# Cosine attention by tiles of 128 tokens: twelve heads a turn, row sums from ones columns, roots of two tiles at once

## The diff under test

The phase now works by turns of one tile with all twelve heads, fully unrolled: 41 turns, of which an inner one touches tiles at nine lags. The input is read from `big` directly, which gets a 97th row of ones, set at the start of the MLP phase before it. The scores use K of 32 rows in three row groups and a two-head key mask that GpSimd multiplies out of the transposed keys. The row sums come from two ones columns beside the values, so the output of the mixing is by token; it is divided on VectorE and transposed on TensorE. The reciprocal root is a first guess with other constants and two steps, 11 small operations on GpSimd, done for two tiles at once; the scaling of q and k moves from VectorE to GpSimd. The diff, cut to its core:

```diff
-    L_S, L_V, L_VCOPY = (10, 6, 9)
-    L_SUM, L_T, L_PV = L_S + 1, L_S + 3, L_S + 4
...
+    L_N, L_P, L_Q, L_K, L_S, L_V, L_T, L_PV, L_O = 1, 2, 3, 4, 5, 6, 6, 7, 8
+    TURNS = NT + L_O + 1
+    VRING = 2
+    QRING = 4
+    STEPS = 11
...
+        ps_s = mem.ps("ps_s", (P, PAIRS, 512))
+        ps_t = mem.ps("ps_t", (P, 2, 512))
+        ps_x = mem.ps("ps_x")
+        ps_k = mem.ps("ps_k")
         ps_o = mem.ps("ps_o")
...
+                def project_qk(i, n):
+                    wait(pe, qk_copied, n)
+                    wait(pe, v_even, done_by(i, L_V))
+                    wait(pe, v_odd, done_by(i, L_V))
+                    layer(pe, ps_x[:, 0:2 * DIM], [big[0:HALF, 0, columns(n)], big[0:HALF + 1, 1, columns(n)]],
+                          [qkv_w[0:HALF, 0, 0:2 * DIM], qkv_w[0:HALF + 1, 1, 0:2 * DIM]]).then_inc(qk_mm, 1)
+                def project_values(i, n):
+                    wait(pe, qk_copied, done_by(i - 1, 0))
+                    wait(pe, v_even, n)
+                    wait(pe, v_odd, n)
+                    for a in range(2):
+                        for c in range(2):
+                            rows = HALF + c
+                            for odd in range(2):
+                                c0 = 2 * DIM + odd * HALF
+                                last = pe.matmul(ps_x[span(odd, SEQ), span(a, HALF)], big[0:rows, c, n * P + a * SEQ:n * P + (a + 1) * SEQ],
+                                                 qkv_w[0:rows, c, c0:c0 + HALF], start=(c == 0), stop=(c == 1))
+                    last.then_inc(v_mm, 1)
+                def turn_qk(i, n):
+                    pe.wait_ge(qkn_ready, n + 1)
+                    wait(pe, ot_ready, done_by(i - 1, L_O))
+                    wait(pe, qkt_ready, n)
+                    for m in range(4):
+                        last = pe.transpose(ps_k[0:HALF, span(m, P)], qkn[:, n % 2, span(m, HALF)], w["ident"][:, :])
+                    last.then_inc(qkt_mm, 1)
+                def scores(n):
+                    pe.wait_ge(masked, n + 1)
+                    pe.wait_ge(qkt_ready, n + 1)
+                    wait(pe, shift_done, n)
+                    for c in range(2):
+                        for a in range(2):
+                            for b in range(PAIRS):
+                                rows = span(b, 2 * HD)
+                                last = pe.matmul(ps_s[span(a, SEQ), b, span(c, P)], qkT[rows, n % 2, c, span(a, SEQ)],
+                                                 kmask[rows, n % 2, c, :, span(a, SEQ)], start=True, stop=True)
+                    last.then_inc(scored, 1)
+                def transposes(n):
+                    pe.wait_ge(exped, n + 1)
+                    wait(pe, pt_ready, n)
+                    for c in range(2):
+                        for b in range(PAIRS):
+                            last = pe.transpose(ps_t[:, c, span(b, P)],
+                                                probs[:, n % 2, b, 2 * c:2 * c + 2, :].rearrange("p h k -> p (h k)"), w["ident"][:, :])
+                    last.then_inc(turned, 1)
+                def mix(n):
+                    pe.wait_ge(pt_ready, n + 1)
+                    pe.wait_ge(v_even, n + 1)
+                    pe.wait_ge(v_odd, n + 1)
+                    wait(pe, o_done, n)
+                    for c in range(2):
+                        for b in range(PAIRS):
+                            pair = PAIRS * c + b
+                            for a in range(2):
+                                last = pe.matmul(ps_o[span(a, SEQ), pair * (SUMS + 2):(pair + 1) * (SUMS + 2)],
+                                                 probsT[:, n % 2, c, b, span(a, SEQ)], vblk[:, n % VRING, a, pair, :],
+                                                 start=True, stop=True)
+                    last.then_inc(mixed, 1)
+                def turn_o(i, n):
+                    pe.wait_ge(o_done, n + 1)
+                    wait(pe, qkt_ready, done_by(i, L_K))
+                    wait(pe, ot_ready, n)
+                    for c in range(2):
+                        last = pe.transpose(ps_k[0:HALF, span(c, P)], o[:, n % 2, span(c, HALF)], w["ident"][:, :])
+                    last.then_inc(ot_mm, 1)
...
+                for i in range(TURNS):
+                    if tile(i, L_K) is not None:
+                        turn_qk(i, tile(i, L_K))
+                    if tile(i, L_V) is not None:
+                        project_values(i, tile(i, L_V))
+                    if tile(i, L_S) is not None:
+                        scores(tile(i, L_S))
+                    if tile(i, L_PV) is not None:
+                        mix(tile(i, L_PV))
+                    if tile(i, L_O) is not None:
+                        turn_o(i, tile(i, L_O))
+                    if tile(i, 0) is not None:
+                        project_qk(i, tile(i, 0))
+                    if tile(i, L_T) is not None:
+                        transposes(tile(i, L_T))
...
+                act.activation(scale_exp[:, :], scale_min[:, :], ACT.Exp).then_inc(gain_set, 1)
+                act.wait_ge(ones_set, 2)
+                for i in range(TURNS):
+                    n = tile(i, L_PV)
+                    if n is not None:
+                        act.wait_ge(turned, n + 1)
+                        act.activation(probsT[:, n % 2, :, :, :].rearrange("p c b q -> p c (b q)"), ps_t[:, :, 0:PAIRS * P],
+                    n = tile(i, L_K)
+                    if n is not None:
+                        act.wait_ge(qkt_mm, n + 1)
+                        wait(act, scored, n - 1)
+                        act.activation(qkT[:, n % 2, :, :].rearrange("p m t -> p (m t)"), ps_k[0:HALF, :], ACT.Copy).then_inc(qkt_ready, 1)
+                    n = tile(i, L_V)
+                    if n is not None:
+                        act.wait_ge(v_mm, n + 1)
+                        wait(act, mixed, n - VRING + 1)
+                        act.activation(vblk[span(0, SEQ), n % VRING, :, :, span(0, HD)],
+                                       ps_x[span(0, SEQ), 0:DIM].rearrange("p (a b d) -> p a b d", a=2, d=HD),
+                                       ACT.Copy).then_inc(v_even, 1)
+                    n = tile(i, L_T)
+                    if n is not None:
+                        act.wait_ge(shift_done, n + 1)
+                        wait(act, turned, n - 1)
+                        act.activation(probs[:, n % 2, :, :, :], shifted[:, n % 2, :, :, :], ACT.Exp).then_inc(exped, 1)
+                    n = tile(i, L_O)
+                    if n is not None:
+                        act.wait_ge(ot_mm, n + 1)
+                        act.activation(big[0:HALF, :, columns(n)], ps_k[0:HALF, 0:2 * P].rearrange("p (c t) -> p c t", c=2),
+                                       ACT.Copy).then_inc(ot_ready, 1)
+                    n = tile(i, L_N)
+                    if n is not None:
+                        act.wait_ge(qk_copied, n + 1)
+                        wait(act, norm_summed, n - 1)
+                        act.activation(square[:, n % 2, :], qk[:, n % QRING, :], ACT.Square).then_inc(squared, 1)
+                    n = tile(i, 0)
+                    if n is not None:
+                        act.wait_ge(qk_mm, n + 1)
+                        wait(act, qkn_ready, n - QRING + 1)
+                        act.activation(qk[:, n % QRING, :], ps_x[:, 0:2 * DIM], ACT.Copy).then_inc(qk_copied, 1)
...
+                def first_step(m):
+                    done = STEPS * m
+                    pool.wait_ge(guessed, m + 1)
+                    pool.wait_ge(floored, m + 1)
+                    pool.tensor_tensor(root_a[:, :, :], guess[:, m % 2, :, :], guess[:, m % 2, :, :], ALU.mult).then_inc(step_done, 1)
+                    pool.wait_ge(step_done, done + 1)
+                    pool.tensor_tensor(root_b[:, :, :], root_a[:, :, :], floor2[:, m % 2, :, :], ALU.mult).then_inc(step_done, 1)
+                    pool.wait_ge(step_done, done + 2)
+                    pool.tensor_tensor(root_a[:, :, :], first_c[:, :, :], root_b[:, :, :], ALU.subtract).then_inc(step_done, 1)
+                    pool.wait_ge(step_done, done + 3)
+                    pool.tensor_tensor(root[:, :, :], root_a[:, :, :], guess[:, m % 2, :, :], ALU.mult).then_inc(step_done, 1)
+                def second_step(m):
+                    done = STEPS * m + 4
+                    pool.wait_ge(step_done, done)
+                    pool.tensor_tensor(root_a[:, :, :], root[:, :, :], root[:, :, :], ALU.mult).then_inc(step_done, 1)
+                    pool.wait_ge(step_done, done + 1)
+                    pool.tensor_tensor(root_b[:, :, :], root_a[:, :, :], floor2[:, m % 2, :, :], ALU.mult).then_inc(step_done, 1)
+                    pool.wait_ge(step_done, done + 2)
+                    pool.tensor_tensor(root_a[:, :, :], root_b[:, :, :], second_c[:, :, :], ALU.add).then_inc(step_done, 1)
+                    pool.wait_ge(step_done, done + 3)
```

(272 more changed lines are left out.)

114 lines of the change are left out of this document (3 added, 111 removed).

## What the kernel has to compute

```python
H = 12
qkv = x @ in_proj_weight.T + in_proj_bias
q, k, v = jnp.split(qkv, 3, axis=-1)          # heads of 16 features
attn = jnp.einsum('nhld,nhmd->nhlm', _normalize(q), _normalize(k))
ls = jnp.exp(jnp.minimum(logit_scale, LOGIT_SCALE_MAX))
attn = jax.nn.softmax(attn * ls[None], axis=-1)
o = jnp.einsum('nhlm,nhmd->nhld', attn, v) * head_scale[None]
return o @ out_w.T + out_b
```

## Baseline

| what | value |
|---|---|
| median of 3 runs | 1191.75 us |
| profiled execution | 1189.75 us, span 1188.0 us |
| granted TensorE clock over the span | 0.955 |
| busy, of the span | PE 92%, PEld 75%, DVE 67%, ACT 51%, POOL 40% |
| cosine phase, by the timeline | first projection at 527.0 us, last store into `by_token` ends at 733.35 us |

### One profiled run, no edit

How to read it: one execution, slowest core, us unless ns; L and a number is a source line. 1 busy time by engine, 2 the same in 40 slices (tenths; PEclk the granted TensorE clock), 3 DMA queues, 4 the chain that set the end, 5 groups by cost and what they waited for, 6 DMA issues and landing times. The chain is left out here.

```text
span 1188.0 us, 27606 instructions
## 1 busy us (share of the span) xinstructions
PE 1091.7 (92%) x9820; PEld 890.5 (75%) x9820; DVE 791.4 (67%) x1791; ACT 599.9 (51%) x1129; POOL 479.0 (40%) x653
## 2 busy tenths in 40 slices
PE   7999998699996999967999997896799988999997
PEld 7988987578885888854555555663688877989987
DVE  4766766088885787755899896882588873545542
ACT  0332332188784555533666666762688763232231
POOL 3467556167775122222545443220477760110010
PEclk8999999599999999978999999897899998999999
DMA  9732422113331111101111111663132312321221
GB/s 258 201 127 93 141 84 80 41 58 106 89 89 55 41 54 53 40 27 28 39 29 38 28 34 48 215 212 109 42 109 84 109 50 62 78 72 54 57 80 41
DMA packets 107816, 96.57 MB, mean 81 GB/s; under 512 B 20934, under 2 KB 101385, under 8 KB 106698
## 3 DMA queue, kind: packets, MB, share of 16 engines
q1 hardware_dynamic: 101322, 89.02, 26.0%
q10 hardware_dynamic: 6400, 6.29, 1.5%
HBM read 54.26 MB, written 34.73 MB: 75 GB/s over the span
## 5 line engine op out<-in xcount | busy, mean ns | idle before, releaser
L1232 POOL TENSOR_TENSOR cos_probs<-cos_probs,cos_rtotal 128x384 f32<-128x384 f32 x64 | 53.2, 832 | 79.7 <-DVE cos_rtotal L1272 79.1
L227 PE MATMUL patch_ps_patch<-front_patch_w,patch_raw 128*128 128x192 f32 x384 | 68.2, 337 | 6.6 <-DMA patch_raw<-in_patches 6.6
L227 PEld LDWEIGHTS patch_ps_patch<-front_patch_w,patch_raw 128*128 128x128 f32 x384 | 65.7, 198 | 7.6 <-DMA patch_raw<-in_patches 4.9
L512 POOL TENSOR_TENSOR patch_hT_low<-patch_hT,patch_hT_high 128x512 fp32r<-128x512 f32 x48 | 65.5, 1385 | 14.4 <-DVE patch_hT_high L561 14.2
L227 PE MATMUL last_ps_f<-weights_fc,last_hT 128*128 128x192 f32 x384 | 67.0, 328 | 0.8 <-ACT last_hT L1977 0.8
L227 PEld LDWEIGHTS last_ps_f<-weights_fc,last_hT 128*128 128x128 f32 x384 | 62.2, 190 | 2.6 <-ACT last_hT L1977 1.7
L1977 ACT ACTIVATE last_hT<-last_ps_h,weights_ffn_shift 128x512 f32<-128x512 f32 x48 | 33.1, 689 | 57.8 <-PE last_ps_h L267 57.8
L227 PE MATMUL cos_ps_x<-weights_cos_qkv,weights_part_xT 97*128 97x384 f32 (+1 forms) x128 | 50.4, 542 | 9.0 <-DMA weights_part_xT<-by_token 9.0
L2005 POOL TENSOR_TENSOR last_rstd<-last_vare,last_power 128x4 f32<-128x4 f32 x8 | 8.1, 1013 | 124.0 <-DVE last_vare L2038 124.0
L872 POOL TENSOR_TENSOR tok_probs<-tok_probs,tok_rtotal 128x768 f32<-128x768 f32 x32 | 47.1, 1471 | 26.8 <-DVE tok_rtotal L930 26.2
L872 POOL TENSOR_TENSOR ffn_probs<-ffn_probs,ffn_rtotal 128x768 f32<-128x768 f32 x32 | 47.1, 1471 | 26.6 <-DVE ffn_rtotal L930 26.4
(11 more groups left out here) (296 smaller groups left out, 3341.5 us busy)
## 6 DMA issues: line engine op xcount, KB each, us to landing
patch_raw<-in_patches SPq DMA_DIRECT2D x8, 1536.0 KB, 7.8
scratch_y<-patch_yT ACTq DMA_DIRECT2D x16, 384.0 KB, 8.2
weights_part_xs<-scratch_y SPq DMA_DIRECT2D x16, 384.0 KB, 3.4
scratch_zn<-router_znT SPq DMA_DIRECT2D x16, 384.0 KB, 3.7
weights_part_xs<-scratch_zn SPq DMA_DIRECT2D x16, 384.0 KB, 3.5
ffn_res<-scratch_zb SPq DMA_DIRECT2D x16, 200.0 KB, 2.8
scratch_x<-patch_x SPq DMA_DIRECT2D x8, 384.0 KB, 3.0
tok_res<-scratch_x SPq DMA_DIRECT2D x16, 192.0 KB, 2.7
```

The costliest lines, as they stand in the source:

```text
L227: last = pe.matmul(out, a, b, start=(n == 0), stop=(n == len(lhs) - 1))
L512: pool.tensor_tensor(hT_low[:, k, :], hT[:, k % HRING, :], hT_high[:, k, :].bitcast(F32), ALU.subtract).then_inc(h_low, 1)
L1232: pool.tensor_tensor(probs[:, ring, :, :], probs[:, ring, :, :], rtotal[:, ring % 2, :].unsqueeze(2).to_broadcast([P, HH, SEQ]), ALU.mult) ...
```

## Timing with the edit

The edit cost 4.0% of the run time.

The kernel went from 1191.29 us (median of 4 runs) to 1237.34 us (4 runs, 1233.39 to 1246.49): 1.0396 times the time, 95% interval 1.0336 to 1.0457. The profiled execution took 1239.34 us, its span is 1237.6 us.

A forecast was written before the change was run, and what follows sets the result against it. TensorE was taken to bound the kernel where the change acts; relieved, a loop with GpSimd would make pairs 12.6 us against 11.67, +15 us over 16, less some 7 at the ends: net +8, 1200 us, range 1186 to 1214.

The forecast's parts named there:

- The scores: In each tile's turn on TensorE: fall from 1.7 us a tile to window attention's form, 24 records in 0.61 us.
- the mixing: In each tile's turn on TensorE: stays near 0.6 us.
- the loop closes: TensorE's q and k transposes await GpSimd's scaling, GpSimd's mask awaits the transposes; otherwise 4.9 us a tile, about 1160 us.
- the turn with the roots: Odd turn, eleven root steps between mask and scaling: next turn opens after 7.75 us, TensorE idle some 2.8.
- TensorE's own turn: TensorE's work per tile in the changed phase: near 4.9 us, where a tile took 5.83 us.
- the even turn: Turn without root steps: takes TensorE's 4.9 us.
- The sum: Two tiles take 12.6 us against 11.67, +15 us over 16 pairs; ends give back some 7; net +8 us.
- the top of the range: Upper end of the whole-kernel forecast, 1214 us: allows for a lower clock after TensorE's stalls.
- the ends of the phase: Phase start and end: some 7 us back, no input DMA wait, no roots behind last pair, drain some 8 us.
- The 8 us forecast for the loop with its ends: Whole kernel: net +8 us, from +15 us over 16 pairs with some 7 us given back at the ends.

## Looking back

### Why the prediction had the direction right and the size wrong

The forecast was 1200 us, 8 above before, with a range of 1186 to 1214. The kernel took 1237.34 us, 46 above before.

- **The main cause of the slowdown: a loop between two engines, and the clock that its stalls cost.** A turn opens with transposes of q and k on TensorE that need GpSimd's scaling; GpSimd's turn opens with the mask that needs those transposes; and every second turn has eleven root steps between mask and scaling. With the roots moved behind the scaling the kernel took 1169.68 us; with the loop kept and the stall filled with useless matmuls, 1205.76 us; as changed, 1237.34 us. So the loop's idle time costs 36.1 us and the lower clock another 31.6 us. The move also puts the scaling one turn later; that lag alone, with the roots left in their place, relieved nothing (1250.73 us). Against the two costs stands a gain of 21.2 us (1190.85 to 1169.68) from the cheaper turn.

- **That the loop closes, and how long it is:** right. The forecast for the turn with the roots was 7.75 us; measured are 7.43 to 7.64, by the same steps: 1.77 us from the opening to the mask, mask 1.04, each root step 0.29 plus 0.08 of idle, scaling 0.84.

- **That TensorE's own turn falls from 5.83 us to 4.9:** right, from scores in three row groups as the window attention already had them. Turns at the full clock in which TensorE does not wait are 4.99 to 5.03 us. The scores come at 0.61 us, as forecast; only the mixing, which was said to stay near 0.6, takes 0.82 us from start to start (629.45 to 630.27), and it took 0.72 before. The Trainium skill, "TensorEngine Tiling (Array Packing)", Key Properties, says that different tiles can load weights and multiply in parallel; by that rule, the trace agrees: with three row groups the scores of a tile, 24 records, take 0.61 us from start to start at the full clock (644.31 less 643.70), where they took 1.7 us for the same number of columns.

- **That the even turn, the one without the roots, takes TensorE's 4.9 us: the step that failed.** The sum priced this turn at the full clock; a lower clock behind the stalls stood only in the top of the range, 14 us above the forecast. The twelve even turns from 566 to 749 us take 91.5 us, 7.6 each: four at 5.03 us, one at 7.74, seven at 8.85 to 9.28. In the stretch 639.9 to 649.2 us TensorE is busy the whole time and its granted clock is 0.50, 1.2 GHz, right behind a stall of 2.28 us. With the stall filled, twelve pairs take 149.4 us where they take 182.3 in the changed kernel, and 31.2 of these 32.9 us lie in the even turns. That is the whole of the 31.6 us between the two kernels. The Trainium skill, "TensorE: Matmul & The Clock Gate", Part 1, says that the clock is gated between 1.2 and 2.4 GHz by how busy the engine has recently been; by that rule, the trace agrees: the levels are 0.50 and 1.00, and the low one set in behind idle time, at most 2 us after a stall's end.

- **That the ends of the phase give back 7 us:** wrong by some 9. With the stall filled, the loop's pairs of 12.45 us against 11.67 make 12.5 us over 16, and the kernel was 14.9 us slower, so the ends cost about 2 us. Without the loop it is the same: pairs of 9.99 us would save 26.9 us over 16, and the kernel gained 21.2, one turn more of filling and draining among the ends. TensorE fills the pipeline at a clock of 0.65 up to 560 us in the kernel with the stall filled and at 0.50 in the changed one, where it had 0.75 before. How the cost of the ends divides further is open. The 8 us forecast for the loop with its ends was thus too low as well; the loop alone, without the clock, made the kernel 14.9 us slower.

### What to carry to other kernels

Follow the order of each engine through one turn and look for a pair that opens its turn by waiting for the other's last operation: everything between is then on the path, however low the engine's mean load (GpSimd was busy 20 of 40 us). Put long work that nobody needs yet behind what the next turn waits for; here the order, with the turn of lag that it needs, was worth 67.7 us. And price a repeated stall of TensorE twice, once as idle time and once as the turns behind it at half the clock; filling the stall tells the two apart.

### What the runs showed of the hardware that was not expected

In the middle of the phase, from 580 to 740 us, the clock fell to 0.50 seven times behind stalls of 1.9 to 2.3 us in front of the transposes, although 10 us and more of unbroken work lay between one stall and the next. It fell within about half a us of the stall's end and then stayed low for about 10 us each time, although TensorE was busy throughout. The fall does not follow every stall: those that end at 627.45 and 639.92 us have the same 2.28 us of idle in the timeline, and only the second was followed by the low clock. What decides between them no run here shows. Nine matmuls on the identity that left 0.25 us of idle in front of the transposes kept the clock at 1.00 from 600 to 700 us.
